# Turning one head's attention probabilities on VectorE, by way of DRAM, in ten of sixteen steps

**Trace summary.** How to read it: one execution, slowest core, us unless ns; L and a number is a source line. 1 busy time by engine, 2 the same in 40 slices (tenths; PEclk the granted TensorE clock), 3 DMA queues, 4 the chain that set the end, 5 groups by cost and what they waited for, 6 DMA issues and landing times.

```text
span 380.7 us, 6234 instructions; the slowest of 8 cores (377.7 to 380.7 us)
## 1 busy us (share of the span) xinstructions
PE 370.7 (97%) x1974; PEld 317.6 (83%) x1974; DVE 278.1 (73%) x688; ACT 234.6 (62%) x563; POOL 155.0 (41%) x217
## 2 busy tenths in 40 slices
PE   6799999999999999999999999999999999999996
PEld 4577888999899988888889988888888888888885
DVE  5477868777977798547377779797877987599514
ACT  4345358888888886645478888986656343733410
POOL 1341323465356444422206643955555556160000
PEclk9799999999999999999999999999999999999999
DMA  7963534346644755243314556385157110002003
GB/s 170 287 177 93 131 111 111 82 113 177 179 117 117 186 169 136 60 110 84 84 35 108 163 140 175 85 251 154 28 170 237 38 28 28 2 0 83 29 0 111
DMA packets 29424, 43.40 MB, mean 114 GB/s; under 512 B 4176, under 2 KB 10576, under 8 KB 29392
## 3 DMA queue, kind: packets, MB, share of 16 engines
q1 hardware_dynamic: 29392, 43.01, 41.4%
HBM read 20.98 MB, written 5.24 MB: 69 GB/s over the span
## 4 chain that ended last, share of the span: by engine, by line
PE 91%; DVE 3%; DMA 2%; POOL 1%; SPq 1%; issue 1%; ACT 1%; DVEq 0%; POOLq 0%
PE job L585 22%; PE job L674 11%; PE tr L631 9%; PE out L654 9%; PE score L682 9%; PE job L599 8%; PE out L682 8%; PE score L617 5%; PE score L620 5%; PE out L599 2%; DMA first_stage<-wv 2%; PE out L585 1%; PE tr L694 1%; SPq L428 1%; DVE first_xn L960 0%
## 5 line engine op out<-in xcount | busy, mean ns | idle before, releaser
L1184 POOL TENSOR_SCALAR probs<-probs,inv_sums 128x256 f32<-128x256 f32 (+1 forms) x128 | 67.8, 542 | 121.1 <-DVE inv_sums L977 121.1
L815 ACT ACTIVATE probs<-probs,neg_max 128x256 f32<-128x256 f32 (+1 forms) x128 | 70.8, 558 | 17.1 <-DVE neg_max L970 16.9
L970 DVE CUSTOM_DVE_ANT_0 probs<-score,band 128x256 f32<-128x256 f32 (+1 forms) x128 | 57.0, 481 | 3.0 <-PE score L620 2.0
L983 DVE TENSOR_TENSOR pT<-tr,pT 128x512 fp32r<-128x512 f32 (+1 forms) x96 | 53.1, 594 | 7.1 <-ACT pT L827 5.6
L585 PE MATMUL job<-ctxT,wqk 128*128 128x512 f32 x192 | 54.0, 419 | 1.2 <-ACT wqk L801 0.7
L827 ACT ACTIVATE pT<-tr 128x512 fp32r<-128x512 f32 (+1 forms) x96 | 45.1, 519 | 15.5 <-PE tr L631 15.5
L585 PE MATMUL job<-xT,wqk 128*128 128x512 f32 x180 | 47.2, 399 | 0.0
L631 PE MATMUL tr<-ident,probs 128*128 128x128 f32 x320 | 43.3, 273 | 0.0
L654 PE MATMUL out<-pT,v 128*128 128x256 f32 (+3 forms) x256 | 42.4, 308 | 0.0
L585 PEld LDWEIGHTS job<-ctxT,wqk 128*128 128x128 f32 x192 | 34.8, 195 | 8.9 <-ACT wqk L801 1.0
L599 PE MATMUL job<-wv_parts,ctxT 128*128 128x512 f32 x144 | 37.4, 409 | 2.4 <-POOL wv_parts L1159 1.7
(11 more groups left out here) (136 smaller groups left out, 625.3 us busy)
## 6 DMA issues: line engine op xcount, KB each, us to landing
k_twice<-k_hi SPq DMA_DIRECT2D x64, 128.0 KB, 3.0
q_stack<-q_parts SPq DMA_DIRECT2D x64, 128.0 KB, 2.3
heads<-out_sb SPq DMA_DIRECT2D x12, 256.0 KB, 3.5
heads_raw<-heads SPq DMA_DIRECT2D x8, 384.0 KB, 5.0
ring<-wk SPq DMA_DIRECT2D x9, 256.0 KB, 3.4
ring<-wq SPq DMA_DIRECT2D x9, 256.0 KB, 3.0
x<-x SPq DMA_DIRECT2D x8, 256.0 KB, 8.9
ring<-wo SPq DMA_DIRECT2D x8, 256.0 KB, 3.1
```

The source lines that it names most:

```text
L815: act.activation(probs[:, h, score_span(i)], probs[:, h, score_span(i)], ACT.Exp, bias=neg_max[:, c:c + 1], scale=-1.0, accum_out=sums[:, ...
L970: nc.vector.tensor_tensor_reduce(out=probs[:, h, score_span(i)], in0=score_ps[h][:, 0:n], in1=band[:, at_key:at_key + n], scale=-(HEAD ** ...
L983: dve.tensor_tensor(pT[:, h, LO, first:first + n, :], tr_ps[h][:, 0:n * P].rearrange("p (n m) -> p n m", m=P), pT[:, h, HI, first:first + ...
L1184: pool.tensor_scalar(probs[:, h, score_span(i)], probs[:, h, score_span(i)], inv_sums[:, c:c + 1], 1.0, ALU.mult, ALU.mult).then_inc(norme ...
```

**Starting point.**

| | before |
|---|---|
| median of 3 runs | 381.8 us (381.69 to 382.42) |
| the profiled execution | 382.47 us |
| its span on the slowest core, core 4 | 380.7 us |
| spans of all cores | 377.7 to 380.7 us |
| TensorE matmul busy | 370.7 us, 97% |
| TensorE weight load busy | 317.6 us, 83% |
| VectorE busy | 278.1 us, 73% |
| ScalarE busy | 234.6 us, 62% |
| GpSimd busy | 155.0 us, 41% |
| bytes moved by DMA | 43.40 MB |

**Task.**

```python
def _L0_xattn_ref(query, key, value, Wq, Wk, Wv, Wo):
    ...
    q = (query @ Wq).reshape(Bq, Sq, NUM_HEADS, HEAD_DIM).transpose(0, 2, 1, 3)
    k = (key @ Wk).reshape(Bq, Sq, NUM_HEADS, HEAD_DIM).transpose(0, 2, 1, 3)
    v = (value @ Wv).reshape(Bq, Sq, NUM_HEADS, HEAD_DIM).transpose(0, 2, 1, 3)
    idx = jnp.arange(Sq)
    local_mask = jnp.abs(idx[:, None] - idx[None, :]) > WINDOW
    scores = jnp.einsum('bhqd,bhkd->bhqk', q, k) / jnp.sqrt(jnp.float32(HEAD_DIM))
    scores = jnp.where(local_mask, -jnp.inf, scores)
    attn = jax.nn.softmax(scores, axis=-1)
    out = jnp.einsum('bhqk,bhkd->bhqd', attn, v)
    out = out.transpose(0, 2, 1, 3).reshape(Bq, Sq, EMBED)
    return out @ Wo
...
x = x + jnp.tanh(g_xattn[0]) * _L0_xattn_ref(_layernorm(x, axis=-1), ctx_1024, ctx_1024, L0_xattn_Wq, L0_xattn_Wk, L0_xattn_Wv, L0_xattn_Wo)
x = x + jnp.tanh(g_ffn[0]) * _L0_ffn_ref(_layernorm(x, axis=-1), L0_ffn_W_r, L0_ffn_W_k, L0_ffn_W_v, L0_ffn_mu_r, L0_ffn_mu_k)
```

**Patch.** In steps 1 to 10 the second head's probabilities are no longer transposed by TensorE. VectorE transposes them in blocks of 32x32 into an SBUF tile, which is stored to DRAM (128 rows of 5120 bytes) and loaded again in four transfers that put each 32x32 block into its place. ScalarE makes the high part of all 1280 columns in one instruction and GpSimd the low part in one. TensorE multiplies that head with its values one step later than before, and reads the parts in runs of 32 columns. A part of the reordered list for the steps with projections of v is in the diff. The tile of x of the first batch, which shares memory with the block-transposed tile, is loaded again afterwards.

```diff
+BOUNCED = list(range(1, 11))
+FAR = 1
+Q = 32
+QS = P // Q
+SWAPS = ((0, 8, 2), (8, 2, 3))
+AFTER_BOUNCED = BOUNCED[-1] + 1
+
+
+def turned_heads(s):
+    return (0,) if s in BOUNCED else (0, 1)
...
-    value = [("values", s - 1, h) for h in range(2)]
+    waiting = [("values", s - 2, FAR)] if s - 2 in BOUNCED else []
+    value = [("values", s - 1, h) for h in turned_heads(s - 1)]
+    before_last, after_last = waiting + value[:-1], value[-1:]
...
-        return ([turn[0], ka, score[0], turn[1], kb, score[1]] + v[0:1] + early + [turn[2]] + qa + [score[2]] + late
-                + qb + v[1:2] + [value[0], score[3]] + heads + v[2:3] + [value[1]] + v[3:4])
+        return ([turn[0], ka, score[0], turn[1], kb, score[1]] + early + [turn[2]] + qa + [score[2]] + late
+                + qb + before_last + v[0:2] + [score[3]] + heads + v[2:3] + after_last + v[3:4])
...
+    bounce = [nc.dram_tensor(f"bounce{i}", (P, QS, BLOCKS * Q), F32, kind="Internal").ap() for i in range(2)]
...
+        far_p = at("far_parts", 154 * KB, [P, 2, QS, BLOCKS, Q], F32R)
+        far_raw = at("far_raw", 159 * KB, [P, QS, BLOCKS * Q])
+        pT_after = at("pT_after", 32 * KB, [P, 2, BLOCKS, P], F32R)
...
+            def store_swapped(s):
+
+                n = BOUNCED.index(s)
+                sp.wait_ge(swapped, len(SWAPS) * (n + 1))
+                if n >= 2:
+                    sp.wait_ge(far_loaded, 16 * QS * (n - 1))
+                sp.dma_start(bounce[n % 2], swap_sb[:, :, :, :].rearrange("p b n c -> p b (n c)")).then_inc(swap_stored, 16)
+
+            def load_swapped(s):
+
+                n = BOUNCED.index(s)
+                sp.wait_ge(pv_full[FAR], s)
+                sp.wait_ge(swap_stored, 16 * (n + 1))
+                for b in range(QS):
+                    sp.dma_start(far_raw[b * Q:(b + 1) * Q, :, :],
+                                 bounce[n % 2][:, b, :].rearrange("(a r) f -> r a f", r=Q)).then_inc(far_loaded, 16)
...
+                if s - 1 in BOUNCED:
+                    store_swapped(s - 1)
                 if s < LAST:
                     double_k(s + 1)
+                if s - 1 in BOUNCED:
+                    load_swapped(s - 1)
...
+                if far:
+                    pe.wait_ge(far_lo, BOUNCED.index(s) + 1)
+                else:
+                    pe.wait_ge(tr_done, turn_value(s, len(GROUPS) - 1, h))
...
+                            to = to.rearrange("p (n a c) -> p n a c", a=QS, c=Q)
+                            right = far_p[:, part, :, span, :].rearrange("p a n c -> p n a c")
+                        else:
+                            to = to.rearrange("p (n m) -> p n m", m=P)
+                            right = p_turned(s, h)[:, part, span, :]
...
+            def bounced_hi(s):
+
+                act.wait_ge(far_loaded, 16 * QS * (BOUNCED.index(s) + 1))
+                act.activation(far_p[:, HI, :, :, :].rearrange("p a n c -> p (a n c)"),
+                               far_raw[:, :, :].rearrange("p a f -> p (a f)"), ACT.Copy).then_inc(far_hi, 1)
...
+                if kind == "turn" and what[1] == 0 and what[0] - 1 in BOUNCED:
+                    bounced_hi(what[0] - 1)
...
+                if s - 1 in BOUNCED and i in (0, TILES - 1):
+                    wait_alone(dve, swapped, len(SWAPS) * BOUNCED.index(s - 1) + (1 if i == 0 else 2), dve_passed)
...
+            def swap(s, part):
+
+                first, n, q = SWAPS[part]
+                if part == 0:
+                    dve.wait_ge(x_normed, TILES)
+                    if BOUNCED.index(s) > 0:
+                        dve.wait_ge(swap_stored, 16 * BOUNCED.index(s))
+                dve.wait_ge(normed, 8 * s + 2 * q + FAR + 1)
+                dve.transpose(swap_sb[:, :, first:first + n, :],
+                              probs[:, FAR, first * P:(first + n) * P].rearrange("p (n b r) -> p b n r", b=QS, r=Q)).then_inc(swapped, 1)
...
+                    if what[0] in BOUNCED and what[1] < len(SWAPS):
+                        swap(*what)
...
+            def bounced_lo(s):
+
+                pool.wait_ge(far_hi, BOUNCED.index(s) + 1)
+                pool.tensor_tensor(out=far_p[:, LO, :, :, :].rearrange("p a n c -> p (a n c)"),
+                                   in0=far_raw[:, :, :].rearrange("p a f -> p (a f)"),
+                                   in1=far_p[:, HI, :, :, :].rearrange("p a n c -> p (a n c)").bitcast(F32),
+                                   op=ALU.subtract).then_inc(far_lo, 1)
```

More of the change, by code:

```diff
@@ L126, in one_step @@
             return ([job("q", 2), ("scores", 0, TILES - 1), turn[0], ka, score[0], turn[1], kb, score[1]] + early
-                    + [turn[2], qa, score[2], qb, value[0], score[3], value[1]] + late)
+                    + [turn[2], qa, score[2], qb, *before_last, score[3], *after_last] + late)
         v = [job("v", s % BATCHES, 1, t) for t in range(TILES)] if s in (PAIRS, PAIRS + 1) else []
@@ L199 @@
 LO_AFTER = lagging_lo()
+LAST_VALUES = [[tuple(u[1:]) for u in part if u[0] == "values"][-1] for part in PARTS_OF_PLAN[1:]]
+STORED_IN = {s: n for n, part in enumerate(PARTS_OF_PLAN) for u in part if u[0] == "values" for s in u[1:2]}
+TURNS = [(*u[1:], h) for u in PLAN if u[0] == "turn" for h in turned_heads(u[1])]
 ADDS_AFTER = {}
@@ L207 @@
             later = [m for m in range(later[0], len(PLAN)) if PLAN[m][0] == "turn"]
-        behind = later and (unit[1] == 1 or unit[0] == LAST - 2)
+        behind = later and (tuple(unit) in LAST_VALUES or unit[0] == LAST - 2)
         ADDS_AFTER.setdefault(later[0] if behind else at_unit, []).append(tuple(unit))
@@ L213, in job_value, with turn_value @@
     return JOBS.index(what) + 1
+def turn_value(s, g, h):
+    return TURNS.index((s, g, h)) + 1
 START_JOBS = len([u for u in PARTS_OF_PLAN[0] if u[0] == "job"])
@@ L288, in program @@
         x1 = at("x1", X1, [P, BATCHES, TILES, D])
+        swap_sb = at("swap_sb", X1, [P, QS, BLOCKS, Q])
         ring = at("ring", X1 + 16 * KB, [P, RING, 512])
@@ L335, in program @@
         other_rows_zero = sem("other_rows_zero")
-        x_again = [sem(f"x_again{t}") for t in range(TILES)]
+        x_again = [[sem(f"x_again{b}_{t}") for t in range(TILES)] for b in range(BATCHES)]
         job_full, job_hi, job_done = sem("job_full"), sem("job_hi"), sem("job_done")
@@ L339, in program @@
         tr_full, tr_hi, tr_done = sem("tr_full"), sem("tr_hi"), sem("tr_done")
-        pv_low, pv_half, pv_full, pv_done = sem("pv_low"), sem("pv_half"), sem("pv_full"), sem("pv_done")
+        swapped, swap_stored, far_loaded, far_hi, far_lo = (sem(n) for n in ("swapped", "swap_stored", "far_loaded", "far_hi", "far_lo"))
+        pv_low, pv_half, pv_full, pv_done = ([sem(f"{n}{h}") for h in range(2)] for n in ("pv_low", "pv_half", "pv_full", "pv_done"))
         stored = [sem(f"heads_stored{i}") for i in range(2)]
@@ L410, in xn_tile, with p_turned @@
             return first_xn[:, t, :] if b == 0 else second_xn[t % 3][:, :]
+        def p_turned(s, h):
+            return pT_after if (s, h) == (AFTER_BOUNCED, FAR) else pT[:, h, :, :, :]
         def heads_of(s):
@@ L434, in load_x, with load_x_again @@
                     sp.dma_start(x_tile(b, t), x[b, t]).then_inc(x_loaded[b][t], 16)
-            def load_x_again():
-                sp.wait_ge(scored, TILES * (LAST + 1))
-                sp.wait_ge(heads_lo, TILES)
-                for t in range(TILES):
-                    sp.dma_start(x1[:, 1, t, :], x[1, t]).then_inc(x_again[t], 16)
+            def load_x_again(b):
+                if b == 0:
+                    sp.wait_ge(swap_stored, 16 * len(BOUNCED))
+                else:
+                    sp.wait_ge(scored, TILES * (LAST + 1))
+                    sp.wait_ge(heads_lo, TILES)
+                for t in range(TILES):
+                    sp.dma_start(x1[:, b, t, :], x[b, t]).then_inc(x_again[b][t], 16)
+            def store_swapped(s):
[11 more added lines that the diff above has]
+                                 bounce[n % 2][:, b, :].rearrange("(a r) f -> r a f", r=Q)).then_inc(far_loaded, 16)
             def stack_q(s):
@@ L467, in load_heads @@
                 if n == 0:
-                    sp.wait_ge(pv_done, 2 * (LAST_OF_FIRST + 1))
+                    for h in range(2):
+                        sp.wait_ge(pv_done[h], LAST_OF_FIRST + 1)
                 if n >= 2:
@@ L474, in store_heads @@
                 pair, b = STEPS[s]
-                sp.wait_ge(pv_done, 2 * s + 2)
+                for h in range(2):
+                    sp.wait_ge(pv_done[h], s + 1)
                 sp.dma_start(heads[b, :, :, ORDER[b].index(pair), :].rearrange("t p n -> p t n"),
@@ L524, in _ @@
                         load_chunk(c)
-                    if s - 1 in SPILLED:
-                        store_heads(s - 1)
+                    for done in SPILLED:
+                        if STORED_IN[done] == s:
+                            store_heads(done)
+                    if s == AFTER_BOUNCED + 1:
```

(67 more changed lines are left out.)

9 lines of the change are left out of this document (4 added, 5 removed).

**Effect.** Slower: a run takes 6.6% more time than it did.

| | before | after |
|---|---|---|
| median | 382.27 us (381.69 to 383.16, 10 runs) | 407.26 us (405.74 to 411.11, 10 runs) |
| ratio | | 1.0657, 95% interval 1.0626 to 1.0687 |
| span in the profiled execution | 380.7 us, core 4 | 405.7 us, core 6 |

The kernel became 25 us slower. These lines of the page after show the span, the busy time, the one large DMA queue, the groups that the change touches, and the two new transfers with their time to landing. L1082 is the block transpose on VectorE, L908 the copy on ScalarE, L1290 the subtraction on GpSimd.

A forecast was written before the change was run, and what follows sets the result against it. TensorE, without gaps, was the bound, 13.2 us fewer giving 368.6 us; with the ring limiting plain steps, 8 x 0.6 + 2 x 1.3, about 7.5 us, was kept: 374.3 us, range 367.5 to 386.

The forecast's parts named there:

- TensorE has no gap: Attention steps, 75 to 135 us: TensorE busy all 60.00 us, so what leaves TensorE can leave the time.
- 100 transposes of 0.132 us: Ten transposes leave TensorE in each of ten steps: 13.2 us, which alone would give 368.6 us.
- VectorE loses 1.8 us a step and gains 1.5: Per step, VectorE drops three subtractions, about 1.8 us, and gains 1280 columns of block transposes, estimated at 1.5 us.
- ScalarE the same: Per step, ScalarE loses three evictions of 519 ns and gains one copy of 1280 columns, about as long.
- fit in at 92%: VectorE and ScalarE both stay near 10.3 us a step, some 92% of an 11.2 us step.
- a ring of load, parts, products and next load: Single-buffered far-head loop needs 11.9 to 12.9 us against TensorE's 11.2; plain steps end at about 12, keeping 0.6 of 1.3.
- The load: Return of 640 KB from DRAM in four transfers, put at 5.5 to 6.5 us.
- The two long steps: The two steps with added value projections keep all of their gain, 1.3 us each.
- The way to end slower that was named: Load takes 7.2 us, ring 13.6; eight steps lose 1.1 us each, two gain 1.3: about 388 us; chance of slower 0.24.

The follow-up runs named there:

- ten trips that nobody reads: Changed kernel making all ten trips, but copy and subtraction read only the first trip's data; later loads land in unread tiles: 405.13 us, ratio 1.0599.

**Why the prediction was wrong.**

The forecast was 374.3 us, faster by 7.5; the kernel took 407.3 us, slower by 6.6% (6.3 to 6.9).

The main cause is the place of the block transposes in VectorE's order. Each of the ten steps has two, and the first and larger one, 1.25 us long, reads the probabilities of three of the four tiles of queries. So it needs the third of them (tile 2) normalised by GpSimd. It stands between the last masks of one step and the first masks of the next, and waits for GpSimd about 1.5 us, with everything behind it (all twenty block transposes: 17.2 us of waiting). The first masks could not have gone ahead of it either, as they write the one tile of probabilities that it reads. TensorE's next scores need those masks to have read the score banks, and TensorE stood 19.1 us for the masks.

Three measurements show it. With nine of the ten trips through DRAM left out the kernel still took 403.0 us, in plain steps (those without projections of v) of 14.2 us against 12.45 before, and TensorE stood 18.1 us for the masks. With the block transposes then cut so that the first part needs only a tile normalised long before, the same amount of work, it took 391.0 us, in steps of 12.3 us, and TensorE stood 4.4 us for the masks. With the block transposes then left out in nine steps it took 387.1 us, in steps of about 11.8 us, and TensorE stood 5.5 us for the masks. By the ratios to the kernel before, and left out in this order, trips cost about 4.5 us, the place and wait of the block transposes 12.2, their amount 3.9, and 4.5 us are left. In that last kernel the shorter steps gave back 6.8 us, but the step that pays for the second load of x took 6.3 us more than before, the two in which its one trip is made 5.2, and the one with the extra product 2.0.

Taken in the steps of the forecast:

- TensorE has no gap, and 100 transposes of 0.132 us can leave the time, 13.2 us. The mechanism was right and the size somewhat high: where nothing else held it, a step shortened from 12.45 to 11.35 us, by 1.1 us and not 1.3, with the block transposes left out or in three parts. In the changed kernel itself the step after the long ones took 11.52 us.
- VectorE loses 1.8 us a step and gains 1.5, and ScalarE the same, so both stay near 10.3 us a step and fit in at 92%. The amounts were about right: 1.69 us of block transposes (16.9 us in ten steps; the forecast's 1.5 rested on no row), 1.27 us for the copy, 2.94 us for the subtraction, and VectorE busy 10.4 us a step (41.90 of 60 us, in steps of 14.83 us). **This is the step that failed**: an engine's sum of busy time was taken for proof that it can keep up. It walks its list in order; what counted was what the new instruction waits for, and what stands behind it. With one trip alone 4.06 us went from the last masks of a step to the first of the next in place of 1.93, while in the changed kernel VectorE's busy time did not change (277.7 us, 278.1 before). Plain steps ended at 14.8 us, not at about 12.
- What can take the gain back is a ring of load, parts, products and next load, 11.9 to 12.9 us, from which the forecast took about 12, its fast end. The load was sized right: from its first issue to the copy 5.9 us (153.60 to 159.51 us in the changed kernel, forecast 5.5 to 6.5). But the ring was drawn too small: it left out the block transposes, the order of the one DMA queue and the store of 5.1 us, and ScalarE's other work, which stands behind the copy. From the last block transposed to the end of the subtraction passed 17.9 us (146.59 to 164.48). In the changed kernel the chain of waits runs around both rings in turn, with one trip in two steps. In these pieces of it swap_sb is the block-transposed tile, bounce the tensor in DRAM, and L461 the issuing of weight loads, which stand ahead of the store on the queue:

```profile
128.27 1.25 DVE swap_sb L1082
...
130.01 0.69 DVE q_parts L1030
...
132.50 2.02 SPq L461
...
135.10 4.77 DMA bounce<-swap_sb
...
141.25 4.68 DMA far_raw<-bounce
...
157.96 1.25 DVE swap_sb L1082
```

  29.7 us for two steps is the 14.8 us measured; VectorE's ring alone made 14.2. So, as built, trips and their traffic together cost only some 4.5 us on top, about half of it for the traffic (ten trips that nobody reads against one) and half for waiting, a split hardly clear of the noise. Once the first ring was mended the trip became the limit: with the block transposes in three parts and all ten trips the kernel took 416.5 us, in steps of 16.0 us, 8.4 us more than the changed kernel, as the last part was transposed later.
- The two long steps, with projections of v, keep all of their gain. They did not: 48.46 us in place of 46.89. The second kept 1.0 us, the first lost 2.6. With one trip they took 47.64, with the block transposes also cut in three parts 45.40, so most of this too was VectorE's order.
- Not in the sum at all was the second load of the first batch's x, which the change needs since its memory is taken. 1 MB in front of the heads' load made that take 9.74 us and step 14 longer by 6.7 us. Loaded later, that step fell to 13.10 us, but the kernel only by some 2.8 us.
- The way to end slower that was named, a load of 7.2 us and 388 us, was not the one that ran: the load took 5.9. The 388 us also lay above the forecast's own range, which ended at 386.

On order, the Trainium skill, "Perfetto Trace Analysis", section "Tensor Engine Instruction (MATMUL, LD_WEIGHTS)", says of the execution queues that "ACT/DVE/GPSIMD are strict FIFO". The traces agree: with one trip alone, the subtraction behind the first block transpose had its input from ScalarE at 112.30 us but began at 115.13, behind the block transpose that had waited until 113.96.

What stays open: how long the steps would be with all ten trips and VectorE's order free without a later start of the trip; how much the wait and the length of the first block transpose cost apart; and a second tile of probabilities, or a version that gives the trip two steps, was not tried.

**What to carry to other kernels.**

Before moving work to an engine with idle time, write down where in its order the new instruction stands, which producer it waits for, and what stands behind it that a busy engine needs; the busy share tells none of the three. Ask it too of the pieces: taking eight blocks in one instruction made it wait for the latest of them, and cutting it in the pieces in which its input comes ready gave 12 us where the trips were left out. When one limit is taken away, look for the ring just behind it: with all trips in place the same cut cost 8.4 us, as it made the trip start later. Here steps of 14.2 us from VectorE's order lay under the 14.8 us measured, and only leaving out each part in turn showed it.

**What the runs showed of the hardware.**

The block transpose of fp32 took 1246 ns for 1024 columns and 440 for 256 in the changed kernel, so 1.05 ns for each further column ((1246 - 440) / 768), and about 690 ns for 512 where it was cut in three parts. The Trainium skill, "Vector Engine (DVE) Microarchitecture Reference", section "The reshape front-end and per-opcode configuration", says that the transposing array is pipelined to sustain one element per cycle per lane. The traces agree in that the time grows nearly in proportion to the columns.

The gaps also cost clock. The windows view of the changed kernel has, for each stretch, busy time and instructions of TensorE's matmul and weight load, VectorE, ScalarE and GpSimd, then the granted clock, DMA share and GB/s:

```profile
160.00:170.00 10.00, 8.82 (x37) 7.62 (x38) 8.04 (x24) 7.84 (x20) 7.93 (x9) 0.83 0.80 224
...
260.00:270.00 10.00, 5.76 (x26) 4.71 (x25) 4.04 (x16) 5.08 (x12) 4.90 (x7) 0.72 0.47 122
```

The kernel before was granted 1.00, the 2.4 GHz level, in every such window from 60 to 330 us. After the change parts of some windows were at the 1.2 GHz level, following waits such as the 3.6 us that ended at 265.4 us. It is a small part of the loss: mean clock 0.983 over 405.7 us leaves out 6.9 us of full speed, 0.991 over 380.7 us leaves out 3.4, nearly all of it in the first 20 us (0.84 granted). With copy and subtraction late in the step it was more: 0.86 granted from 135 to 195 us, and the far head's matmuls at a median of 504 ns in place of 311. On this the Trainium skill, "TensorE: Matmul & The Clock Gate", section "What's actually happening", says that the throttled state is the default and activity releases it; the rows agree in part: from 60 to 330 us the clock fell only after the change, when TensorE stood for longer, but not with every wait, as from 75 to 135 us of the changed kernel TensorE stood 11.8 us in all and was granted 1.00.
